# Unweighted graph stages: all tiles swept with two float32r products a block instead of three bf16 products and gathers

### What is the reference?

```python
edge_index = jnp.stack([src, dst])
# L0, SAGE, twice:    agg = segment_sum(h[src], dst) / max(deg, 1);  agg @ Wl.T + bl + h @ Wr.T
# L1, GCN, 128->64:   relu(segment_sum((x @ W)[src] * norm) + b) @ W_lin + b_lin
# L2, GCN, twice:     segment_sum((x @ W)[src] * norm) + b
# L3, three layers of three hops:
for k in range(1, K + 1):
    x = segment_sum(w[:, None] * x[src], dst)
    out = out + x @ W[l, k]
x = _layernorm(x + net(x))      # after each of the four networks
```

### Which lines change?

Stages 0 to 4 have no sparse tiles any more: a split `WHOLE` has 13 dense groups (eleven of four tiles, then three, then two). Features are split into two float32r parts, the upper bits and the rest; stage 2 has both 64-column halves in one tile, so it has one product a block. The counts stay bf16 in HBM; each unit (up to four blocks, 2,048 columns) is loaded into one of four raw buffers and cast to float32r into one of four others, by VectorE or ScalarE by a fixed table. Four lists of lanes give 143 + 353 + 286 + 91 = 873 scatters of counts. GpSimd does no gathers in stages 0 to 4, and scatters the 567 weights one after the other behind the counts. The features no longer pass through tables in HBM in stages 0 to 3.

```diff
-FIRST = Split([4, 4], [4] * 9 + [3, 2], 108, -6)
-EARLY = Split([4, 4], [4] * 9 + [3, 2], 12, 8)
+WHOLE = Split([], [4] * 11 + [3, 2])
 LATE = Split([4, 4, 4, 4], [4] * 7 + [3, 2], 9, -2, last=2)
-SECOND = Split([4, 4], [4] * 9 + [3, 2], 12, 8, FAR, FAR)
-SPLITS = [FIRST, SECOND] + [EARLY] * 3 + [LATE] * 9
-CUTS = [0, 3, 7, len(EARLY.dense)]
+SPLITS = [WHOLE] * STAGES + [LATE] * (STG - STAGES)
+CUTS = [0, 2, 7, 11, len(WHOLE.dense)]
...
+CONVERTED = 4
+RAW = 4
+PASSED = len(WHOLE.dense)
+def by_vector(a, k, u):
+    if a == 2:
+        return u % 2 == 1
+    if k == PASSED - 1:
+        return False
+    return u in ((9, 11) if k == 0 else (1, 3, 5, 7))
...
         def parts_of(a):
-            if a == 2:
-                return [high_parts[0][:, :, 0, :], low_part[0]]
-            return [part_of(a, k) for k in range(PARTS)]
+            return [x_high] if a == 2 else [x_high, x_low]
...
# SyncE
-                sp.wait_ge(lanes_ready, NC)
-                sp.wait_ge(parts_rdy, 1)
...
+                sp.wait_ge(lanes_ready, NC + 1)
+                for a in range(STAGES):
+                    for k, w in enumerate(WHOLE.dense):
                         if a == 0 and k in CUTS:
                             sp.wait_ge(scattered[CUTS.index(k)], LISTS[CUTS.index(k)].lane * 16)
+                        of = counts[k * P:(k + 1) * P, :].rearrange("p (b n) -> p b n", n=512)
+                        for u in range(PASSED):
+                            n = unit_turn(a, k, u)
+                            first, nb = WHOLE.order[u][2], WHOLE.order[u][3]
+                            if n >= RAW:
+                                wait_converted(sp, n - RAW)
+                            to = raw[n % RAW][:, 0:nb * w * P].rearrange("p (b n) -> p b n", b=nb)
+                            sp.dma_start(to, of[:, first:first + nb, 0:w * P]).then_inc(raw_in[n % RAW], 16)
...
# GpSimd
-                for a, p in enumerate(SPLITS):
...
+                for i in range(LISTS[NC].lane):
+                    scatter(NC, i)
+                for a in range(STAGES, STG):
...
-                        while a < STAGES and put * p.pairs * CHP < (c + 1) * (QUOTA[a] - WINDOW):
-                            scatter(NC, sum(QUOTA[:a]) + put)
-                            put += 1
...
# ScalarE (VectorE the same with tensor_copy and vector_converted)
+            def converts(n):
+                act.wait_ge(raw_in[n % RAW], (n // RAW + 1) * 16)
+                if n >= CONVERTED:
+                    act.wait_ge(unit_used, n - CONVERTED + 1)
+                cols = unit_columns(n)
+                act.activation(converted[n % CONVERTED][:, 0:cols], raw[n % RAW][:, 0:cols], ACT.Copy).then_inc(scalar_converted, 1)
...
# TensorE
+            def swept(n):
+                a, k, u = n // (PASSED * PASSED), n // PASSED % PASSED, n % PASSED
+                w, first, nb = WHOLE.dense[k], WHOLE.order[u][2], WHOLE.order[u][3]
+                at = DENSE_AT[a, k]
+                bank, own = dense_bank[at % 2], KINDS[a] in (2, 3, 4)
+                if u == 0 and at >= 2:
+                    pe.wait_ge(z_done, at - 1)
+                if k == 0 and a:
+                    pe.wait_ge(x_rdy, GROUP0[a - 1] + u + 1)
+                wait_converted(pe, n)
+                for o in range(nb):
+                    for i, part in enumerate(parts_of(a)):
+                        last = u == PASSED - 1 and o == nb - 1 and i == len(parts_of(a)) - 1
+                        ins = pe.matmul(bank[:, 0:w * P], part[:, first + o, :], converted[n % CONVERTED][:, o * w * P:(o + 1) * w * P],
+                                        start=u == 0 and o == 0 and i == 0, stop=last and not own)
+                if u == PASSED - 1 and own:
+                    ins = selves(a, bank, WHOLE.starts[k], w)
+                ins.then_inc(unit_used, 1)
...
# VectorE
+            def split_up(high, low, x):
+                rest = rest_of[:, 0:x.shape[1], 0:x.shape[2]]
+                then(V.tensor_single_scalar(rest.bitcast(I32), x.bitcast(I32), -4096, ALU.bitwise_and))
+                V.tensor_copy(high, rest)
+                return V.tensor_tensor(low, x, rest, ALU.subtract)
...
+            def passed_on(a, u):
+                first, w = WHOLE.order[u][2], WHOLE.order[u][3]
+                sl = slice(first, first + w)
+                dve.wait_ge(unit_used, unit_turn(a, PASSED - 1, u) + 1)
+                if a == 1:
+                    ins = split_up(x_high[:, sl, 0:D1], x_high[:, sl, D1:D], acc[:, sl, 0:D1])
+                else:
+                    ins = split_up(x_high[:, sl, :], x_low[:, sl, :], acc[:, sl, :])
+                ins.then_inc(x_rdy, 1)
+                dve.wait_ge(x_rdy, GROUP0[a] + u + 1)
```

More of the change, by code:

```diff
@@ L8 @@
 BF16 = mybir.dt.bfloat16
+F32R = mybir.dt.float32r
 ALU = mybir.AluOpType
@@ L132, in __init__ @@
         self.width = NEAR + self.lane + NEAR + 1
-        assert NEAR < self.lane <= self.edge0
-LISTS = [Lanes(chunk0, chunk1, (EARLY.ns + 4 * CUTS[i]) * P, min((EARLY.ns + 4 * CUTS[i + 1]) * P, N))
-         for i, (chunk0, chunk1) in enumerate(((132, 347), (334, 619), (607, CHUNKS)))]
+        assert NEAR < self.lane and (not chunk0 or self.lane <= self.edge0)
+LISTS = [Lanes(chunk0, chunk1, 4 * CUTS[i] * P, min(4 * CUTS[i + 1] * P, N))
+         for i, (chunk0, chunk1) in enumerate(((0, 143), (130, 483), (469, 755), (741, CHUNKS)))]
 LISTS.append(Lanes(265, CHUNKS, LATE.ns * P, N))
@@ L167, with ending @@
 AHEAD_UNITS = 6
+CONVERTED = 4
[7 more added lines that the diff above has]
+    return u in ((9, 11) if k == 0 else (1, 3, 5, 7))
+BY_VECTOR = [by_vector(a, k, u) for a in range(STAGES) for k in range(PASSED) for u in range(PASSED)]
+VECTOR_BY = [0] + list(itertools.accumulate(BY_VECTOR))
+SCALAR_BY = [n - v for n, v in enumerate(VECTOR_BY)]
+SUMS, TURN, MIX, HIDE = 1, 3, 5, 5
+def ending(n):
+    return [divmod(n, PASSED * PASSED)[0:1] + (n // PASSED % PASSED,)] if 0 <= n < UNIT0[STAGES] and n % PASSED == PASSED - 1 else []
 def pace(a, c):
@@ L178, in turning @@
 def turning(beat):
-    return [(a, r) for a in range(STG) if 0 <= beat - BEAT0[a] < 2 * SPLITS[a].beats
+    return [(a, r) for a in range(STAGES, STG) if 0 <= beat - BEAT0[a] < 2 * SPLITS[a].beats
             for r in range(SPLITS[a].ng) if BEAT0[a] + SPLITS[a].turns[r] == beat]
@@ L191, in xo_turn @@
 def xo_turn(a, r):
-    return sum(SPLITS[i].ng for i in (0, 1, 2, 3, 4, 7, 10) if i < a) + r
+    return sum(SPLITS[i].ng for i in (4, 7, 10) if i < a) + r
 def turns_back(kind):
@@ L208, in program @@
     ctx = ExitStack()
+    room_bytes, x_bytes, ring_bytes, hot_bytes = (SLOTS * UNIT * 256 + TILES * D) * 4, TILES * D * 4, CHP * D * 4, SPAN * P * 4
+    x_at = nc.bump_sbuf(x_bytes + room_bytes + ring_bytes + hot_bytes)[0]
+    room_at = x_at + x_bytes
+    ring_at = room_at + room_bytes
+    hot_at = ring_at + ring_bytes
     with ctx:
@@ L232, in program @@
         xres = sb("xres", [P, TILES, D])
-        hcur = sb("hcur", [P, TILES, D])
+        hcur = nc.alloc_sbuf_tensor_at("hcur", [P, TILES, D], F32, offset=x_at)
+        x_high = nc.alloc_sbuf_tensor_at("x_high", [P, TILES, D], F32R, offset=x_at)
+        x_low = nc.alloc_sbuf_tensor_at("x_low", [P, TILES, D], F32R, offset=room_at)
+        converted = [nc.alloc_sbuf_tensor_at(f"converted{i}", [P, UNIT * 512], F32R, offset=at) for i, at in enumerate(
+            [room_at + x_bytes + i * UNIT * 2048 for i in range(CONVERTED - 1)] + [ring_at])]
+        raw = [nc.alloc_sbuf_tensor_at(f"raw{i}", [P, UNIT * 512], BF16, offset=at) for i, at in enumerate(
+            [ring_at + UNIT * 2048 + i * UNIT * 1024 for i in range(2)] + [hot_at + i * UNIT * 1024 for i in range(2)])]
+        assert x_bytes + 3 * UNIT * 2048 <= room_bytes and UNIT * 4096 <= ring_bytes and UNIT * 2048 <= (SPAN - 4) * P * 4
         outacc = xres
@@ L278, in program @@
         small = SLOTS * UNIT * 256
-        rflat = sb("room", [P, small + TILES * D])[:, :]
+        rflat = nc.alloc_sbuf_tensor_at("room", [P, small + TILES * D], F32, offset=room_at)[:, :]
         room = rflat[:, 0:SLOTS * UNIT * 512].rearrange("p (s n) -> p s n", s=SLOTS)
[L281 to L285, removed]
         ring = rflat[:, 0:RING * D].rearrange("p (r d) -> p r d", d=D)
@@ L322, in program @@
         ident = sb("ident", [P, P])
[L323 removed]
+        ident_r = sb("ident_r", [P, P], F32R)
         zero_col = sb("zero_col", [P, 1, 1])
@@ L407, in program @@
         unit_in = [sem(f"unit_in{i}") for i in range(SLOTS)]
+        raw_in = [sem(f"raw_in{i}") for i in range(RAW)]
+        vector_converted, scalar_converted = names("vector_converted scalar_converted")
         (unit_used, row_high_in, row_parts_in, batch_done, x_rdy, rows_out, z_done, f_zt_ps, f_zt_done, f_h_ps, f_h_done,
@@ L680, in fast @@
                 pool.wait_ge(lanes_ready, NC + 1)
-                assert sum(QUOTA) == LISTS[NC].lane
-                for a, p in enumerate(SPLITS):
[L683 to L688, removed]
```

(201 more changed lines are left out.)

141 lines of the change are left out of this document (52 added, 89 removed).

### Where does the old version spend its time?

One profiled execution on the slowest core, in us unless ns is written; L12 is line 12 of the kernel. 1 busy time (PEld: TensorE's weight loads), 2 busy tenths in 40 slices (PEclk: granted clock), 3 DMA queues, 4 the chain that ended last, 5 costly groups with the idle time before them and its releaser, 6 DMA issues.

```text
span 6740.6 us, 83924 instructions
## 1 busy us (share of the span) xinstructions
PE 5489.1 (81%) x29669; PEld 2922.1 (43%) x29670; DVE 3536.9 (52%) x9923; ACT 1309.6 (19%) x3688; POOL 4647.8 (69%) x4671
## 2 busy tenths in 40 slices
PE   0010560979888999989999999999999999999998
PEld 0010230544544454445544545455454455545444
DVE  8970800534454343435555475554646655455576
ACT  0000000101111000113233232332322323233222
POOL 4787777777756777777577575766757657577664
PEclk9999785999999999999999999999999999999999
DMA  9776340656677666778889898888988888889876
GB/s 363 286 305 243 89 142 2 196 169 186 187 230 221 205 204 212 229 254 315 300 309 320 305 322 300 294 307 310 322 304 311 308 295 308 303 320 309 319 285 220
DMA packets 657251, 1754.15 MB, mean 260 GB/s; under 512 B 131674, under 2 KB 406675, under 8 KB 554392
## 3 DMA queue, kind: packets, MB, share of 16 engines
q1 hardware_dynamic: 401066, 1408.82, 59.6%
q0 software_dynamic: 148368, 218.90, 10.8%
q10 hardware_dynamic: 107388, 120.98, 5.2%
HBM read 1513.28 MB, written 236.26 MB: 260 GB/s over the span
## 4 chain that ended last, share of the span: by engine, by line
PE 53%; POOL 19%; DVE 12%; issue 9%; DMA 5%; ACT 2%; ACTq 0%; POOLq 0%; SPq 0%; DVEq 0%
PE pwide L1157 37%; POOL counts L652 11%; PE pwide L1153 9%; POOL ring_f L695 4%; DMA ring_f<-table,f_src 4%; POOL weights L652 4%; PE pstep L1187 3%; PE pwide L1246 1%; DVE hot L1734 1%; DVE ring_f L1729 1%; DVE room L1348 1%; DVE lane_val L1353 1%; DVE ring_f L1733 1%; DVE stats L1853 1%; DVE zz L1756 1%
## 5 line engine op out<-in xcount | busy, mean ns | idle before, releaser
L695 POOL DMA_INDIRECT ring_f<-table,f_src x3168 | 3097.3, 978 | 1509.7 <-issue 786.6
L1157 PE MATMUL pwide<-room,acc 128*128 128x512 f32 (+2 forms) x4410 | 1887.7, 572 | 27.5 <-DMA room<-weights 27.5
L1157 PE MATMUL pwide<-room,hcur 128*128 128x512 f32 (+2 forms) x3528 | 1499.9, 569 | 0.0
L1729 DVE SCALAR_TENSOR_TENSOR ring_f<-ring_f,f_wgt 128x128 f32<-128x128 f32 x2592 | 759.1, 347 | 1104.4 <-ACT ring_f L796 1100.4
L796 ACT ACTIVATE ring_f<-ring_f,f_wgt 128x128 bf16<-128x128 f32 x2592 | 884.1, 393 | 1748.8 <-DMA ring_f<-table,f_src 952.5
L1157 PEld LDWEIGHTS pwide<-room,acc 128*128 128x128 f32 x4410 | 807.0, 193 | 713.3 <-issue 652.3
L652 POOL DMA_INDIRECT counts<-lane_val,lane_idx x725 | 812.8, 1121 | 326.0 <-issue 249.0
L1153 PE MATMUL pwide<-room,hcur 128*128 128x512 bf16 (+2 forms) x2695 | 819.9, 372 | 239.1 <-DMA room<-counts 239.1
L1153 PE MATMUL pwide<-room 128*128 128x512 bf16 (+2 forms) x2695 | 999.9, 372 | 0.0
L1157 PEld LDWEIGHTS pwide<-room,hcur 128*128 128x128 f32 x3528 | 640.8, 191 | 538.6 <-issue 489.6
L1187 PEld LDWEIGHTS pstep<-hot,ring_f 128*128 128x128 bf16 x6624 | 405.3, 99 | 684.4 <-issue 345.0
(11 more groups left out here) (340 smaller groups left out, 3342.6 us busy)
## 6 DMA issues: line engine op xcount, KB each, us to landing
room<-weights SPq DMA_DIRECT2D x693, 1024.0 KB
room<-counts SPq DMA_DIRECT2D x495, 512.0 KB
room<-weights SPq DMA_DIRECT2D x162, 768.0 KB
weights<-zz SPq DMA_DIRECT2D x63, 1792.0 KB
room<-weights SPq DMA_DIRECT2D x162, 512.0 KB
counts<-zz ACTq DMA_DIRECT2D x44, 1568.0 KB, 8.5
ring_f<-table,f_src POOLq DMA_INDIRECT x3168
room<-counts SPq DMA_DIRECT2D x100, 384.0 KB
```

What stands on the lines that cost most here:

```text
L695: pool.indirect_dma_start(out=ring_f[:, slot, :], out_offset=None, in_=rows_from[:, :], in_offset=bass.IndirectOffsetOnAxis(ap=f_src[:, c: ...
L1157: ins = pe.matmul(bank[:, 0:w * P], x_of(a)[:, first + o, :], room[:, n % SLOTS, o * w * P:(o + 1) * w * P], start=begins, stop=ends)
L1729: ins = V.scalar_tensor_tensor(rows_[:, i, :], rows_[:, i, :], f_wgt[:, batch * HB + i:batch * HB + i + 1], high[:, i, :], ALU.mult, ALU.s ...
```

### What were the times without the change?

| | |
|---|---|
| time, three runs | 6741.1 us median (6738.74 to 6741.11) |
| profiled execution, its own time | 6742.86 us |
| its span | 6740.6 us |
| PE busy | 5489.1 us (81%) |
| GpSimd (POOL) busy | 4647.8 us (69%) |
| VectorE (DVE) busy | 3536.9 us (52%) |
| ScalarE (ACT) busy | 1309.6 us (19%) |
| mean HBM traffic | 260 GB/s |

### Did it help?

Run time went up by 156.8%.

The changed kernel takes 17,315.0 us (median of four runs, 17,307.55 to 17,316.61) against 6,741.1 us before: a ratio of 2.568, 95% interval 2.564 to 2.573. It went another way through the program than before. The kernel holds two: `fast`, the sweeps described above, and `whole`, a general way that gathers every edge's row and takes any graph. The program chooses between them at run time, after testing the graph.

What follows compares the result with a forecast made beforehand. GpSimd's scatters bound the start, then TensorE's products the stages, with count loads bounding the one-product stage. Four stages at 3 x 315 + 256 = 1,200 us instead of 1,495 save about 290 us, giving 6,450 us, range 6,330 to 6,570.

Steps and rivals of the forecast that it cites:

- a stage sweeps 13 x 49 = 637 blocks with two products: Changed unweighted stages: 1,274 products on TensorE take 259 us, with some 55 us of other work added.
- Its way to slower: Products of the changed stages: float32r runs like float32 halves, 461 ns each, whole about 7,370 us; slower had chance 0.09.
- GpSimd's scatters set the pace of the start: Start of the kernel: count scatters come at about 78 in 100 us and end shortly before 1,200 us.
- The sum for the sweep: Second stage to first weighted product: 3 x 315 + 256 = 1,200 us instead of 1,495, about 290 us saved.
- forecast near 2,650 us: End of the unweighted stages: the weighted stages begin near 2,650 us, where the first weighted product stood at 2,944.
- Start of the second stage "about 1,450": Before the sweeps of the second stage: it starts about 1,450 us and the change hardly moves it.
- the 190 us of the sum: Start, on GpSimd: 873 count scatters instead of 725 cost 148 x 1.28 = 190 us more.
- Two-product stages at 315 us each: Three unweighted stages after the start: 259 us of products plus some 55 us, so 315 us each.
- The one-product stage at 256 us: Unweighted stage with one product: bound by loading its 79 MB of counts at 307 GB/s, 256 us.
- Weight scatters done "in time": GpSimd behind the counts: 567 weight scatters take 740 us, about 1,350 to 2,090, before the weighted stages near 2,650.
- The casts fit: Casts to float32r: at most 2.3 us a unit, 21 us on ScalarE for nine of 13 units; TensorE needs 21.
- the 0.09 for slower: Whole kernel: chance 0.09 that the change makes it slower, against 0.88 for faster and 0.03 for the same.

### Why was the prediction wrong?

**The main cause is a name that is bound twice, by which the program leaves the fast way.** The changed kernel took 2.57 times as long (17,315.0 us after 6,741.1 us). Its new schedule line sets `MIX` to 5, while the test of the graph that decides between the way with the sweeps and the general way, which gathers the row of every edge, reads `MIX` for its upper limit: 19 x 128 = 2,432 edges in a tile became 8 x 128 = 1,024, below the test's own lower limit of 1,920. Every graph fails, and all 14 stages run in the general way, with 11,648 indirect gathers of 1.37 us each, 15,953 us together. Shown from both sides: the kernel before, with that one limit lowered and nothing else, took 17,258.4 us with the same 11,648 gathers; the changed kernel, with the schedule constant under a name of its own (and the scatters' pad slots 128 apart), took 6,539.05 us and is called the mended kernel below; with the pad slots moved alone it took 17,312.19 us.

**The step that failed: which program runs.** The prediction summed the sweep, "a stage sweeps 13 x 49 = 637 blocks with two products", and took for granted that the program reaches it. The choice depends on a test at run time, one of whose constants the change touches. The line stands in the whole diff, though not in the cut of it that is printed; no step of the prediction asks who else reads a name that the diff binds. Its way to slower, float32r at the pace of float32 halves (7,370 us), was another mechanism and did not come about: 512-column float32r products run at 227 ns, where the bf16 products took 216.

**Where the time went instead.** The prediction let GpSimd's scatters set the pace of the start and TensorE's products that of the stages. In the general way GpSimd and the transfers it starts have the largest part in all 14 stages: its gathers and their landing are 34% and 20% of the chain that ended last, and 24% is issue, time in which the engine waited for nothing that the profile shows. The weighted stages, which the prediction left as they were, went the general way too: 1,140 us a stage on average, where the nine weighted stages before took 3,796 us together, 422 each.

**The sum for the sweep, once it runs, came near, in part by luck.** Predicted were 6,450 us and 291 us of gain; the mended kernel took 6,539 us, 210 us less than the kernel before on the same chip (ratio 0.969, interval 0.968 to 0.971). The first weighted product, forecast near 2,650 us, came at 2,728.87: 79 us late, 25 of them from the start, 5 from the two-product stages and 48 from the one-product stage. Term by term:

- Start of the second stage "about 1,450", hardly moved: wrong. That time was read from a row of products of the kernel before that lie 92 us inside its second stage, which starts at 1,357.4 us; the four stages took 397 us each there on average, not 374. In the mended kernel the second stage starts at 1,475.4, 118 us later. The last count scatter starts at 1,431.5 instead of 1,171.0 us, 260 us later and not the 190 us of the sum: those behind the choice of the way begin 45 us later (288.9 after 244.2 us) and come every 1.46 us on average in both kernels, not every 1.28. The gathers that fell away gave back about 142 us, not 187. The late reading of 1,450 hid most of this move; that is luck.
- Two-product stages at 315 us each: right. They took 328, 302 and 320 us, 949 together where 945 were expected, although the product itself is 5% dearer than the 216 ns used.
- The one-product stage at 256 us, from 307 GB/s: low. It took 304 us and loads at 259 GB/s, no less time than the fourth stage with its two products (302 us). What holds the loads there stays open.
- Weight scatters done "in time": right. They ran from 1,432.8 to 2,258.7 us, later than the 1,350 to 2,090 of the sum. Left out entirely, they moved the first weighted product by 5.4 us.
- The casts fit: right for the two-product stages. One of 2,048 columns takes 1.91 us on ScalarE and 1.25 us on VectorE, under the 2.3 us used.

**The range and the chances.** The range of 6,330 to 6,570 us would have held the mended kernel, and missed the kernel as changed by a factor of 2.6: neither it nor the 0.09 for slower had a term for a program that takes another branch.

### What carries over to other kernels?

A kernel that tests its data and keeps a general way has two times, and a change to any constant can move it from one to the other: before costing a diff, look up every name that it binds and every reader of that name, and evaluate the test with the new numbers. After a run, look first for the groups that the change should have made (here `converted` and `x_high`); if none is there, no argument about their cost applies. Since the general way computes the same function, only the time and the trace show the slip.

### What did the runs show of the hardware?

- In the general way GpSimd is busy 0.95 us with each indirect gather of 128 rows and they come every 1.37 us, over 11,648 of them, while DMA moves 52 GB/s at a busy share of 0.18.
- A busy TensorE need not have its full clock. The rows show 100 us of the changed kernel, in which it sums the nodes' degrees with products of one column, and the mended kernel's second stage (busy us of PE, weight loads, DVE, ACT, POOL; then granted clock, DMA share, GB/s). In the first TensorE is busy 100 of 100 us and is granted 0.50, the lower of its two levels (1.2 of 2.4 GHz); in the second, with products of up to 512 columns, it is busy 336 of 340 us and has 1.00. In the general way's stages, with 128-column products and 591 of 1,000 us busy, it has 0.52.

```profile
500.00:600.00 100.00, 100.00 (x470) 100.00 (x471) 49.77 (x234) 0.00 (x0) 0.00 (x0) 0.50 0.00 0
...
1460.00:1800.00 340.00, 336.38 (x1812) 291.34 (x1811) 154.87 (x392) 231.24 (x187) 259.33 (x240) 1.00 0.78 242
```
